# Attention over eight images on one core: transposes of maxima and denominators moved from TensorE to VectorE, the first probability sum to VectorE, key steps to GpSimd

## The chip, the cores and the metric

One Trainium2 chip, one of its cores. The metric is the device time in microseconds of one execution, as the median of three runs.

## What is computed

The reference normalises each of 8 images (1024 pixels, 64 channels, 8 groups), projects it to queries, keys and values, and attends every pixel to every pixel of its image:

```python
xn = group_norm(x, gamma, beta); xf = xn.reshape(8, 1024, 64)
q, k, v = xf @ wq + bq, xf @ wk + bk, xf @ wv + bv
attn = softmax(einsum('bnc,bmc->bnm', q, k) * 64 ** -0.5)
out = einsum('bnm,bmc->bnc', attn, v) @ wp + bp
return (xf + out).reshape(8, 32, 32, 64)
```

## The kernel before

Each engine has its own instruction list, written out by hand; semaphores order them, and an engine that waits holds everything behind it in its list. After a setup that handles image 0 and begins image 1, a loop over `b` = 0 to 6 (image `b` in its attention stage) runs three images at once. `p = b + 1` is the image whose row maxima are being found, `s = b + 2` the one that is normalised and projected, `z = b + 3` the one whose mean and variance are taken. Image 7 has a stretch of its own (`LAST`).

**Scores and probabilities.** Queries and keys are split in a rounded part and a remainder (`q_hi`, `q_lo`, `key_hi`, `key_lo`). The 1024 keys of an image are taken as eight tiles `i` of 128. `score_terms` makes a tile of scores [128 keys, 1024 queries] out of three products and accumulates differences: after the first tile each adds the step from one block of keys to the next, so that the row maximum is subtracted once, at tiles 0 and 1 (`subtract_max`, L740 and L748, from `max_rows`). `keyed` holds the normalised image, its first keys and these steps (`STEPS`, 384 columns, L540 on VectorE and for images 0 and 1 L271 on GpSimd). ScalarE takes the exponential of a tile (`exp_tile`, L417) into `probs[i]`; TensorE multiplies it with the values into `attn` (`weigh_values`, L795). There are two score buffers: tile `i` needs the exponential of tile `i - 2` to be done (`buffer_free`).

**Maxima.** For image `p`, `max_chunk` (L713) makes the scores of 128 queries against all keys in `wide`, one buffer, and VectorE reduces it (`reduce_chunk`, L547) into one column of `chunk_max`. Chunk `j + 1` needs the reduction of chunk `j` (`next_max_chunk`). The eight columns are then turned on TensorE (`transpose_max`, L728), copied by VectorE (`copy_maxT`, L555) to `max_T` [8, 128] and placed by two DMAs of SyncE in two rows of `max_rows` (L231).

**Denominators.** GpSimd adds the eight tiles of probabilities into `prob_sum` in seven additions of [128, 1024] (`sum_probs`, L290); for image 7 VectorE does it (L589). While image `b + 1` is in its attention stage, TensorE sums them over the partitions with a matrix of ones (`denominators`, L803, into `misc`), ScalarE copies the result (`copy_den`, L430), TensorE turns it (`turn_denominators`, two matmuls, L810), VectorE inverts (L560). `project_outcome` (L818) and VectorE's `divide` (L566) and `finish` (L578) end the image, SyncE stores it.

**The order around the change.** In a loop pass TensorE runs: chunk 0, tiles 0 and 1, chunk 1, tiles 2 and 3, chunk 2, values of tiles 0 and 1, mean of `z`, denominators of `b - 1`, chunk 3, tiles 4 and 5, chunk 4, turning of the denominators, values 2 and 3, chunk 5, tiles 6 and 7, chunk 6, values 4 and 5, chunk 7, projection and turning of image `s` (L700, L706), variance (L694), turning of the maxima, values 6 and 7, projection of the outcome of `b - 1`. VectorE's list has the reductions of the eight chunks, with everything else between them. GpSimd's has seven sums, `rstd_of(z)` (L263) and `split_keys(s)` (L278). ScalarE's has, between exponentials, `copy_attn` (L424), `gain_of` (L357), `normalise` (L376, L379), `sum_squares`, and at the end `round_keys` (L406, waits for the key steps), `round_q` (L364), `copy_values` (L410). In pass 0 `rstd_of(2)` stands behind the sum of tile 3 in GpSimd's list, and ScalarE's `gain_of(2)` and `normalise(2)` stand ahead of the exponential of tile 5.

Of the kernel before, what the change touches and what calls it, by code (L numbers as in the profile page):

```python
# [6 lines left out]
def attention_block(nc, bp, beta, packed_in, x_turned, out):  # L7
    fp32 = mybir.dt.float32
    fp32r = mybir.dt.float32r
    ALU = mybir.AluOpType  # L10
# [10 lines left out]
    ROWS = P // DEN_TILES  # L21
    SCALE = float(C) ** -0.5
    EPS = 1e-5
    RING = 3
    SUMS = T - 1
# [10 lines left out]
    with ctx:  # L36
# [44 lines left out]
        chunk_max = sb("chunk_max", [P, BATCH, T])  # L81
# [10 lines left out]
        max_T = [sb(f"max_T{u}", [T, P], fp32r) for u in range(2)]  # L92
# [4 lines left out]
        den_rows = [sb(f"den_rows{u}", [P, PIXELS // DEN_TILES]) for u in range(2)]  # L97
# [66 lines left out]
        first_step_done = sem("first_step_done")  # L164
# [7 lines left out]
        maxT_made = sem("maxT_made")  # L172
        maxT_copied = sem("maxT_copied")
# [5 lines left out]
        attn_copied = sem("attn_copied")  # L179
        sum_done = sem("sum_done")  # L180
        last_sum_done = sem("last_sum_done")
        den_made = sem("den_made")
        den_copied = sem("den_copied")
# [36 lines left out]
        def _(sp):  # L220
# [3 lines left out]
            def place_max(p):  # L224
                sp.wait_ge(maxT_copied, p)
                if p <= 2:
                    sp.wait_ge(rows_cleared, 2)
                else:
                    sp.wait_ge(scores_made, T * (p - 1))
                for row in (0, C):  # L230
                    sp.dma_start(max_rows[p % 2][row:row + 1, :].bitcast(fp32).rearrange("o (t q) -> o t q", t=T),  # L231
                                 max_T[p % 2][:, :].bitcast(fp32)).then_inc(max_placed[p % 2], DMA)
# [27 lines left out]
        def _(pool):  # L260
# [5 lines left out]
            def first_steps(s):  # L266
# [4 lines left out]
                nc.gpsimd.tensor_tensor(keyed[s][:, STEPS], keyed[s][:, 0:HALF - P], keyed[s][:, P:HALF],  # L271
                                        ALU.subtract).then_inc(first_step_done, 1)
# [8 lines left out]
            def sum_probs(b, i):  # L281
                pool.wait_ge(exp_done, T * b + i + 1)
                if i == 1:
                    if b >= 2:
                        pool.wait_ge(den_made, b - 1)
                    so_far = probs[0]
                else:
                    pool.wait_ge(sum_done, SUMS * b + i - 1)
                    so_far = prob_sum[b % 2]
                nc.gpsimd.tensor_tensor(prob_sum[b % 2][:, :], so_far[:, :], probs[i][:, :],  # L290
# [9 lines left out]
            first_steps(0)  # L300
# [7 lines left out]
            for j in range(T - 1):  # L308
                pool.wait_ge(max_done, j + 1)
                nc.gpsimd.tensor_tensor(diag_max[:, j * P:(j + 1) * P], identity,  # L310
                                        chunk_max[:, 0, j:j + 1].to_broadcast([P, P]), ALU.mult).then_inc(diag_done, 1)
            first_steps(1)
# [5 lines left out]
            for b in range(LAST):  # L318
                s, z = b + 2, b + 3
                for i in range(1, T):  # L320
# [3 lines left out]
                if exists(z):  # L324
                    rstd_of(z)
# [4 lines left out]
        def _(act):  # L330
# [7 lines left out]
            def copy_mean(z):  # L338
                act.wait_ge(mean_made, max(z, 3) + 1)
                if z > 3:  # L340
                    act.wait_ge(den_made, z - 3)
                nc.scalar.copy(minus_mean[:, z:z + 1],
                               misc[:, SECOND_MEAN_COL if z == 2 else MEAN_COL]).then_inc(mean_done, 1)

            def sum_squares(z):
                if z < 2:
                    act.wait_ge(first_mean_done, z + 1)
                else:
                    act.wait_ge(mean_done, z - 1)
# [17 lines left out]
            def normalise(s):  # L367
                if s == 1:
                    act.wait_ge(first_mean_done, 2)
                else:  # L370
                    act.wait_ge(mean_done, s - 1)
# [26 lines left out]
            def round_keys(s):  # L398
                act.wait_ge(first_key_done, s + 1)
                if s < 2:  # L400
                    act.wait_ge(first_step_done, s + 1)
                else:
                    act.wait_ge(step_done, s - 1)
# [8 lines left out]
            def exp_tile(b, i):  # L412
                act.wait_ge(scores_made, T * b + i + 1)
                if b > 0:
                    act.wait_ge(pv_done, T * (b - 1) + i + 1)
                    act.wait_ge(sum_done, SUMS * (b - 1) + max(i, 1))
# [8 lines left out]

            def copy_den(b, made_in):
                act.wait_ge(den_made, b + 1)
                if b >= 2:
                    act.wait_ge(den_turned, b - 1)
                nc.scalar.copy(den_rows[b % 2][:, :], made_in[:, 0:PIXELS // DEN_TILES]).then_inc(den_copied, 1)  # L430
# [19 lines left out]
            for x_half in range(2):  # L450
# [18 lines left out]
                                 scale=chunk_max[:, 0, T - 1:T]).then_inc(last_diag_done, 1)  # L469

            for b in range(BATCH):
                s, z = b + 2, b + 3
                if b > 0:
                    copy_attn(b - 1)
                exp_tile(b, 0)
# [4 lines left out]
                if b > 0 and exists(s):  # L480
                    gain_of(s)
                exp_tile(b, 3)
                if b == 0:
                    copy_mean(2)
                    sum_squares(2)
                if exists(z):
                    copy_mean(z)
                if b > 0:
                    copy_den(b - 1, misc)
                    if exists(s):  # L490
                        normalise(s)
# [19 lines left out]
            copy_den(LAST, wide)  # L511
# [6 lines left out]
        def _(dve):  # L518
# [4 lines left out]

            def add_bias(s, made_in):
# [3 lines left out]
                nc.vector.tensor_tensor(pixels(residual[s][:, :]), pixels(made_in), per_channel(bias_out[:, :]),  # L528
                                        ALU.add).then_inc(residual_done, 1)

# [7 lines left out]
            def key_steps(s):  # L538
                dve.wait_ge(xn_done, s)
                nc.vector.tensor_tensor(keyed[s % 2][:, STEPS], keyed[s % 2][:, 0:HALF - P], keyed[s % 2][:, P:HALF],  # L540
                                        ALU.subtract).then_inc(step_done, 1)

# [6 lines left out]
            def copy_maxT(p):  # L549
                dve.wait_ge(maxT_made, p)  # L550
                if exists(p + 2):
                    dve.wait_ge(var_made, p + 3)
                if p >= 3:
                    dve.wait_ge(max_placed[p % 2], 2 * DMA * ((p - 1) // 2))
                nc.vector.tensor_copy(max_T[p % 2][:, :], misc[0:T, 0:P]).then_inc(maxT_copied, 1)  # L555

            def invert(b, made_in):
# [519 lines left out]
```

## Time and profile before

| | |
|---|---|
| median of 3 runs | 191.43 us (191.23 to 191.71) |
| the profiled execution | 191.25 us, of which the span from first to last instruction is 189.4 us |
| TensorE matmul busy | 180.3 us, 95% |
| GpSimd busy | 142.2 us, 75% |
| VectorE busy | 120.6 us, 64% |
| ScalarE busy | 116.7 us, 62% |
| mean granted TensorE clock | 0.982 |

Busy shares are averages over the whole span. The chain that ended last is the list, in order of time, of what each instruction was released by, followed back from the end; a name with "x12" in it is a run of twelve instructions. The timeline lists an engine's instructions with their start, and in brackets how long the engine had been idle and who released it. PEld is TensorE's loading of weights, which runs ahead of the matmuls.

### The profile page before, as it was taken

The page shows a single profiled execution, that of the slowest core. Times are in us where ns is not written, and L with a number is a line of the kernel's source. Part 1 is how long each engine was busy: PE and PEld are TensorE (multiplying, and loading weights), DVE is VectorE, ACT ScalarE, POOL GpSimd, SP SyncE. Part 2 cuts the span into 40 slices and gives each one's busy share as a digit, 9 for nine tenths or more (in the row PEclk, how much of TensorE's full clock was granted, in tenths as well). Part 3 has the DMA queues.
Part 4 walks back from the last instruction along what each step waited for, and adds up shares of the span by engine and source line. Part 5 has one row for each costly group of instructions (what it writes and reads, how often), then busy time and mean ns, then how long its engine had stood idle before and what let it go on. Part 6 is the DMA issues. An engine that isn't in the chain of part 4 may idle for free.

```text
span 189.4 us, 3125 instructions
## 1 busy us (share of the span) xinstructions
PE 180.3 (95%) x1170; PEld 93.2 (49%) x1170; DVE 120.6 (64%) x156; ACT 116.7 (62%) x194; POOL 142.2 (75%) x85
## 2 busy tenths in 40 slices
PE   7976989899999999999999999999999999999992
PEld 7844445445443655446444644456443644444442
DVE  3369476477476775768565856577576846519753
ACT  3585486785795497836786489647664546157511
POOL 4188759897899978997999979997999699960000
PEclk9996699999999999999999999999999999999999
DMA  5550000000000010001000010001000010001002
GB/s 125 197 205 0 0 3 0 2 0 5 0 0 0 3 59 2 0 4 54 3 3 2 2 55 3 0 2 55 3 0 0 6 55 0 0 2 59 0 22 91
DMA packets 3262, 4.84 MB, mean 26 GB/s; under 512 B 704, under 2 KB 1328, under 8 KB 3248
## 3 DMA queue, kind: packets, MB, share of 16 engines
q1 hardware_dynamic: 3248, 4.65, 7.0%
q8 instruction: 9, 0.15, 0.3%
q14 instruction: 5, 0.04, 0.1%
HBM read 2.49 MB, written 2.10 MB: 24 GB/s over the span
## 4 chain that ended last, share of the span: by engine, by line
PE 84%; DVE 5%; POOL 4%; ACT 2%; issue 1%; DMA 1%; SPq 0%; DVEq 0%; POOLq 0%; ACTq 0%
PE attn L795 27%; PE scores L740 26%; PE wide L713 10%; POOL prob_sum L290 4%; PE scores L700 3%; PE misc L818 3%; PE scores L824 3%; DVE chunk_max L547 3%; PE misc L803 2%; PE scores L706 2%; ACT probs L417 2%; PE misc L810 1%; PE misc L728 1%; DMA max_rows<-max_T 1%; PE attn L700 1%
## 5 line engine op out<-in xcount | busy, mean ns | idle before, releaser
L290 POOL TENSOR_TENSOR prob_sum<-prob_sum,probs 128x1024 f32<-128x1024 f32 x42 | 100.6, 2394 | 6.3 <-POOL prob_sum L290 0.5
L547 DVE TENSOR_REDUCE chunk_max<-wide 128x1 f32<-128x1024 f32 x60 | 73.4, 1223 | 43.5 <-PE wide L713 43.0
L417 ACT ACTIVATE probs<-scores 128x1024 f32<-128x1024 f32 x64 | 63.0, 1020 | 19.9 <-PE scores L740 18.8
L795 PE MATMUL attn<-probs,values 128*64 128x512 f32 x256 | 62.0, 605 | 0.0
L713 PE MATMUL wide<-k_hi,q_hi 64*128 64x512 f32 x120 | 29.9, 494 | 2.1 <-DVE chunk_max L547 2.1
L795 PEld LDWEIGHTS attn<-probs,values 128*64 128x64 f32 x256 | 15.5, 136 | 26.6 <-issue 22.1
L740 PE MATMUL scores<-q_hi,key_hi 64*128 64x512 f32 x128 | 27.7, 429 | 0.8 <-ACT probs L417 0.6
L740 PE MATMUL scores<-q_lo,key_hi 64*128 64x512 f32 x128 | 25.6, 394 | 0.0
L740 PE MATMUL scores<-q_hi,key_lo 64*128 64x512 f32 x128 | 25.5, 394 | 0.0
L290 POOL TENSOR_TENSOR prob_sum<-probs 128x1024 f32<-128x1024 f32 x7 | 16.7, 2384 | 10.5 <-ACT probs L417 10.5
L713 PEld LDWEIGHTS wide<-k_hi,q_hi 64*128 64x128 f32 x120 | 11.5, 187 | 24.8 <-DVE chunk_max L547 15.1
L740 PEld LDWEIGHTS scores<-q_hi,key_hi 64*128 64x128 f32 x128 | 12.3, 188 | 8.6 <-ACT probs L417 6.6
L364 ACT ACTIVATE q_hi<-scores,bias_q 128x512 fp32r<-128x512 f32 x13 | 8.3, 684 | 10.1 <-PE scores L700 10.1
L740 PEld LDWEIGHTS scores<-q_lo,key_hi 64*128 64x128 f32 x128 | 12.2, 187 | 2.8
L740 PEld LDWEIGHTS scores<-q_hi,key_lo 64*128 64x128 f32 x128 | 12.4, 189 | 2.0
L424 ACT COPY attn_T<-attn 128x512 f32<-128x512 f32 x7 | 4.1, 585 | 12.8 <-PE attn L795 12.8
L278 POOL TENSOR_TENSOR key_lo<-keyed,key_hi 128x512 fp32r<-128x512 f32 x8 | 10.3, 1289 | 0.8 <-ACT key_hi L406 0.8
L566 DVE TENSOR_TENSOR misc<-misc,inv_den 128x512 f32<-128x512 f32 x7 | 4.9, 699 | 7.5 <-PE misc L818 7.5
L818 PEld LDWEIGHTS misc<-w_vp,attn_T 128*64 128x64 f32 x112 | 6.5, 137 | 3.8 <-issue 3.8
L534 DVE SCALAR_TENSOR_TENSOR q_lo<-scores,bias_q,q_hi 128x512 fp32r<-128x512 f32 x12 | 8.3, 729 | 0.0
L589 DVE TENSOR_TENSOR prob_sum<-prob_sum,probs 128x1024 f32<-128x1024 f32 x6 | 7.3, 1218 | 1.1 <-ACT probs L417 0.7
L263 POOL TENSOR_TENSOR rstd<-var_eps,minus_half 128x1 f32<-128x1 f32 x8 | 4.4, 549 | 4.7 <-DVE var_eps L521 4.7
(123 smaller groups left out, 180.3 us busy)
## 6 DMA issues: line engine op xcount, KB each, us to landing
x_T<-in_x_turned_dram SPq DMA_DIRECT2D x8, 256.0 KB, 6.8
out_dram<-y_out SPq DMA_DIRECT2D x7, 256.0 KB, 2.0
out_dram<-y_out SPq DMA_DIRECT2D x2, 128.0 KB, 1.8
max_rows<-max_T SPq DMA_DIRECT2D x14, 4.0 KB
packed<-in_packed_dram SPq DMA_DIRECT2D x1, 192.0 KB, 4.0
packed<-in_packed_dram SPq DMA_DIRECT2D x1, 130.5 KB, 2.5
bp_all<-in_bp_dram SPq DMA_DIRECT2D x1, 32.0 KB, 4.6
beta_all<-in_beta_dram SPq DMA_DIRECT2D x1, 32.0 KB, 6.3
```

The lines of the kernel that those rows point to most:

```text
L278: nc.gpsimd.tensor_tensor(key_lo[s % RING][:, :], keyed[s % 2][:, KEYS], key_hi[s % RING][:, :].bitcast(fp32), ALU.subtract).then_inc(key_ ...
L290: nc.gpsimd.tensor_tensor(prob_sum[b % 2][:, :], so_far[:, :], probs[i][:, :], ALU.add).then_inc(sum_done, 1)
L364: nc.scalar.activation(q_hi[s % RING][:, half], made_in, ACT.Identity, bias=bias_q[:, 0:1]).then_inc(q_hi_done, 1)
L417: nc.scalar.activation(probs[i][:, :], scores[flip_of(b, i)][:, :], ACT.Exp, scale=SCALE).then_inc(exp_done, 1)
L534: nc.vector.scalar_tensor_tensor(q_lo[s % RING][:, half], made_in, bias_q[:, 0:1], q_hi[s % RING][:, half].bitcast(fp32), ALU.add, ALU.sub ...
L547: nc.vector.reduce_max(chunk_max[:, p, j:j + 1], made_in[:, :], AX.X).then_inc(max_done, 1)
L589: nc.vector.tensor_tensor(prob_sum[b % 2][:, :], so_far[:, :], probs[i][:, :], ALU.add).then_inc(last_sum_done, 1)
L700: product = nc.tensor.matmul(to[x_half], w_qk[rows, :], keyed[s % 2][rows, 0:HALF], start=True, stop=True)
L713: product = nc.tensor.matmul(to[:, half], q_hi[p % RING][rows, chunk], k_hi[p % 2][rows, :], start=True, stop=True)
L740: product = nc.tensor.matmul(scores[flip][:, half], weights, queries[rows, half], start=(tt == 0 and term == 0), stop=(final and term == t ...
L795: product = nc.tensor.matmul(attn[x_half * C:(x_half + 1) * C, :], values[b][:, t * C:(t + 1) * C], probs[i][:, x_half * HALF:(x_half + 1) ...
L818: product = nc.tensor.matmul(misc[cols, tt * P:(tt + 1) * P], attn_T[b % 2][:, queries], w_vp[:, :], start=True, stop=True)
```

## The change

Six things are done.

1. `transpose_max` and `copy_maxT` go. `chunk_max` is widened to 32 columns per image (zeroed once, in the setup, by a memset of 128x256) and `turn_max` turns it with four VectorE transposes of 32x32 straight into `max_T`.
2. `turn_denominators` on TensorE and `copy_den` on ScalarE go. The denominators' matmuls read `prob_sum` in a pattern of 8 runs of 32 columns, and one VectorE transpose of 128x256, out of PSUM, into `den_T`, does the turning.
3. The first addition of each image, tiles 0 and 1, moves from GpSimd to VectorE (`sum_pair`), behind the reduction of chunk 2. GpSimd keeps six.
4. The key steps of images 2 to 7 move from VectorE to GpSimd: in pass 0 behind the sum of tile 6, in later passes ahead of the first sum. `rstd_of(z)` moves ahead of the sum of tile 7.
5. The copies of the means move from ScalarE to VectorE (`copy_means`), behind `sum_pair`; `turn_denominators` and `invert` follow them, ahead of the reduction of chunk 3.
6. On ScalarE `gain_of(s)` and `normalise(s)` move, in passes 1 to 5, from between exponentials 2 to 4 to right behind `copy_attn`, ahead of exponential 0.

```diff
-    SUMS = T - 1
+    SUMS = T - 2
-        chunk_max = sb("chunk_max", [P, BATCH, T])
+        chunk_max = sb("chunk_max", [P, BATCH, SQUARE], fp32r)
...
             def sum_probs(b, i):
                 pool.wait_ge(exp_done, T * b + i + 1)
-                if i == 1:
...
+                if i == 2:
+                    pool.wait_ge(pair_sum_done, b + 1)
                 else:
-                    pool.wait_ge(sum_done, SUMS * b + i - 1)
+                    pool.wait_ge(sum_done, SUMS * b + i - 2)
...
             for b in range(LAST):
                 s, z = b + 2, b + 3
-                for i in range(1, T):
+                if b > 0 and exists(s):
+                    key_steps(s)
+                for i in range(2, T):
                     sum_probs(b, i)
                     if b == 0 and i == 3:
                         rstd_of(2)
-                if exists(z):
-                    rstd_of(z)
+                    if b == 0 and i == T - 2:
+                        key_steps(s)
+                    if exists(z) and i == T - 2:
+                        rstd_of(z)
...
                 if b > 0:
                     copy_attn(b - 1)
+                    if exists(s):
+                        gain_of(s)
+                        normalise(s)
                 exp_tile(b, 0)
...
-            def copy_maxT(p):
-                dve.wait_ge(maxT_made, p)
...
+            def turn_max(p):
+                dve.wait_ge(max_done, T * p + T)
...
+                for g in range(DEN_TILES):
+                    part = slice(g * SQUARE, (g + 1) * SQUARE)
+                    nc.vector.transpose(max_T[p % 2][:, part], chunk_max[part, p, :].bitcast(fp32)).then_inc(max_turned, 1)
+
+            def turn_denominators(b, made_in):
+                dve.wait_ge(den_made, b + 1)
+                nc.vector.transpose(den_T[b % 2][:, :], made_in[:, 0:PIXELS // DEN_TILES]).then_inc(den_turned, 1)
...
                 reduce_chunk(p, 1, wide)
                 reduce_chunk(p, 2, wide)
+                sum_pair(b)
+                if exists(z):
+                    copy_means(b)
+                if b > 0:
+                    turn_denominators(b - 1, misc)
+                    invert(b - 1)
                 reduce_chunk(p, 3, wide)
                 reduce_chunk(p, 4, wide)
...
-                if b > 0:
-                    turn_denominators(b - 1, misc)
                 weigh_values(b, 2)
...
-                transpose_max(p)
                 weigh_values(b, 6)
```

Two engines' lists show the moves. The first place is GpSimd, pass 0, from the second split of keys of the setup on; before (`keyed` is the key steps, `key_lo` the split of keys):

```order
L278 TENSOR_TENSOR key_lo<-keyed,key_hi 128x512 [waits key_hi_done]
L290 TENSOR_TENSOR prob_sum<-probs 128x1024 [waits exp_done]
L290 TENSOR_TENSOR prob_sum<-prob_sum,probs 128x1024 [waits sum_done,exp_done] x2
L263 TENSOR_TENSOR rstd<-var_eps,minus_half 128x1 [waits var_eps_done]
L290 TENSOR_TENSOR prob_sum<-prob_sum,probs 128x1024 [waits sum_done,exp_done] x4
L263 TENSOR_TENSOR rstd<-var_eps,minus_half 128x1 [waits var_eps_done]
L278 TENSOR_TENSOR key_lo<-keyed,key_hi 128x512 [waits key_hi_done]
```

and with the change:

```order
L278 TENSOR_TENSOR key_lo<-keyed,key_hi 128x512 [waits key_hi_done]
L287 TENSOR_TENSOR prob_sum<-prob_sum,probs 128x1024 [waits pair_sum_done,exp_done]
L287 TENSOR_TENSOR prob_sum<-prob_sum,probs 128x1024 [waits sum_done,exp_done]
L263 TENSOR_TENSOR rstd<-var_eps,minus_half 128x1 [waits var_eps_done]
L287 TENSOR_TENSOR prob_sum<-prob_sum,probs 128x1024 [waits sum_done,exp_done] x3
L271 TENSOR_TENSOR keyed<-keyed 128x384 [waits xn_done]
L263 TENSOR_TENSOR rstd<-var_eps,minus_half 128x1 [waits var_eps_done]
L287 TENSOR_TENSOR prob_sum<-prob_sum,probs 128x1024 [waits sum_done,exp_done]
L278 TENSOR_TENSOR key_lo<-keyed,key_hi 128x512 [waits key_hi_done]
```

The first sum left waits for VectorE's pair, and the key steps of image 2 stand behind five of the six sums.

The second place is VectorE, pass 1, from the reduction of chunk 0 to the variance; before:

```order
L566 TENSOR_TENSOR misc<-misc,inv_den 128x512 [waits inv_done,y_made]
L547 TENSOR_REDUCE chunk_max<-wide 128x1 [waits chunk_made]
L578 TENSOR_TENSOR y_out<-misc,residual 128x512 [waits residual_done,y_mul_done]
L547 TENSOR_REDUCE chunk_max<-wide 128x1 [waits chunk_made] x4
L560 RECIPROCAL inv_den<-misc 128x4x2 [waits den_turned]
L540 TENSOR_TENSOR keyed<-keyed 128x384 [waits xn_done]
L547 TENSOR_REDUCE chunk_max<-wide 128x1 [waits chunk_made] x3
L555 CAST max_T<-misc 8x128 [waits max_placed0,var_made,maxT_made]
L521 TENSOR_SCALAR var_eps<-misc 128x1 [waits var_made]
```

and with the change:

```order
L563 TENSOR_TENSOR misc<-misc,inv_den 128x512 [waits inv_done,y_made]
L540 TENSOR_REDUCE chunk_max<-wide 128x1 [waits chunk_made]
L575 TENSOR_TENSOR y_out<-misc,residual 128x512 [waits residual_done,y_mul_done]
L540 TENSOR_REDUCE chunk_max<-wide 128x1 [waits chunk_made] x2
L526 TENSOR_TENSOR prob_sum<-probs 128x1024 [waits den_made,exp_done]
L512 COPY minus_mean<-misc 128x1 [waits den_made]
L552 STREAM_TRANSPOSE den_T<-misc 128x256 [waits den_made]
L556 RECIPROCAL inv_den<-den_T 128x2x4 [waits den_turned]
L540 TENSOR_REDUCE chunk_max<-wide 128x1 [waits chunk_made] x5
L548 STREAM_TRANSPOSE max_T<-chunk_max 32x32 [waits max_placed0,max_done]
L548 STREAM_TRANSPOSE max_T<-chunk_max 32x32 x3
L502 TENSOR_SCALAR var_eps<-misc 128x1 [waits var_made]
```

Between the reductions of chunks 2 and 3 there was nothing and now stand four instructions, of which three wait for the denominators; the one that divides two reductions later is gone from there.

## Rows read from the trace of the kernel before

**Rows 1.** The page, chain that ended last, by engine
```profile
PE 84%; DVE 5%; POOL 4%; ACT 2%; issue 1%; DMA 1%; SPq 0%; DVEq 0%; POOLq 0%; ACTq 0%
```
**Rows 2.** The chain in order of time: start us, length us, what
```profile
95.34 0.37 PE misc L810 x2
...
115.69 0.42 PE wide L713 x2
116.12 0.37 PE misc L810 x2
...
124.47 0.32 PE misc L728 x2
```
**Rows 3.** Timeline of VectorE in pass 4: start us, length us, operation, [idle before, releaser]
```profile
111.42 1.23 DVE L547 TENSOR_REDUCE chunk_max<-wide 128x1 f32<-128x1024 f32 x1 [0.86 <-PE wide L713]
114.34 1.23 DVE L547 TENSOR_REDUCE chunk_max<-wide 128x1 f32<-128x1024 f32 x1 [1.70 <-PE wide L713]
...
117.30 0.20 DVE L560 RECIPROCAL inv_den<-misc 128x8 f32<-128x8 f32 x1
```
**Rows 4.** Timeline of the weight loads, chunk 4 of pass 4
```profile
115.62 0.19 PEld L713 LDWEIGHTS wide<-k_hi,q_hi 64*128 64x128 f32 x2 [0.37 <-DVE chunk_max L547]
```
**Rows 5.** Groups by line: busy us, mean ns of one, idle before
```profile
L589 DVE TENSOR_TENSOR prob_sum<-prob_sum,probs 128x1024 f32<-128x1024 f32 x6 | 7.3, 1218 | 1.1 <-ACT probs L417 0.7
L566 DVE TENSOR_TENSOR misc<-misc,inv_den 128x512 f32<-128x512 f32 x7 | 4.9, 699 | 7.5 <-PE misc L818 7.5
L271 POOL TENSOR_TENSOR keyed<-keyed 128x384 f32<-128x384 f32 x2 | 2.0, 996 | 0.0
L555 DVE CAST max_T<-misc 8x128 fp32r<-8x128 f32 x7 | 2.0, 279 | 4.5 <-PE misc L728 4.5
```
**Rows 6.** Timeline of VectorE, pass 0, reduction of chunk 2
```profile
27.98 1.22 DVE L547 TENSOR_REDUCE chunk_max<-wide 128x1 f32<-128x1024 f32 x1 [0.60 <-PE wide L713]
```
**Rows 7.** Timeline of GpSimd, pass 0, and its six later sums in pass 4
```profile
28.44 4.88 POOL L290 TENSOR_TENSOR prob_sum<-prob_sum,probs 128x1024 f32<-128x1024 f32 x2
33.64 0.55 POOL L263 TENSOR_TENSOR rstd<-var_eps,minus_half 128x1 f32<-128x1 f32 x1 [0.32 <-DVE var_eps L521]
...
36.75 7.66 POOL L290 TENSOR_TENSOR prob_sum<-prob_sum,probs 128x1024 f32<-128x1024 f32 x3 [0.24 <-ACT probs L417]
...
112.72 15.08 POOL L290 TENSOR_TENSOR prob_sum<-prob_sum,probs 128x1024 f32<-128x1024 f32 x6
```
**Rows 8.** Timeline of ScalarE, pass 0, and exponential 0 of pass 4
```profile
34.22 0.29 ACT L357 ACTIVATE gain_col<-rstd,packed 128x1 f32<-128x1 f32 x1 [1.35 <-POOL rstd L263]
...
35.68 1.00 ACT L417 ACTIVATE probs<-scores 128x1024 f32<-128x1024 f32 x1
...
39.77 0.63 ACT L406 CAST key_hi<-keyed 128x512 fp32r<-128x512 f32 x1
41.20 1.26 ACT L364 ACTIVATE q_hi<-scores,bias_q 128x512 fp32r<-128x512 f32 x2 [0.81 <-PE scores L700]
...
108.14 1.98 ACT L417 ACTIVATE probs<-scores 128x1024 f32<-128x1024 f32 x2 [1.64 <-PE scores L740]
```
**Rows 9.** The chain, end of pass 0: the split of q and the residual on VectorE, then tile 0
```profile
42.56 1.32 DVE q_lo L534 x2
43.88 0.61 DVE residual L528
44.62 2.11 PE scores L740 x16
```
**Rows 10.** Timeline of the weight loads, chunk 5 of pass 6
```profile
158.77 0.19 PEld L713 LDWEIGHTS wide<-k_hi,q_hi 64*128 64x128 f32 x2 [0.83 <-DVE chunk_max L547]
```
**Rows 11.** The chain, image 7
```profile
176.54 0.37 PE misc L810 x2
```
**Rows 12.** Stretches: us; busy us (x instructions) of each engine; granted clock; DMA
```profile
12.25:15.75 3.50, 1.49 (x6) 0.59 (x6) 3.50 (x5) 3.31 (x8) 3.50 (x3) 0.99 0.03 9
15.75:22.50 6.75, 6.17 (x19) 3.25 (x21) 4.71 (x5) 2.94 (x7) 4.88 (x10) 0.50 0.00 0
```

More of the change, by code:

```diff
@@ L91, in attention_block @@
         key_lo = [sb(f"key_lo{u}", [P, HALF], fp32r) for u in range(RING)]
-        max_T = [sb(f"max_T{u}", [T, P], fp32r) for u in range(2)]
+        max_T = [sb(f"max_T{u}", [SQUARE, P]) for u in range(2)]
         max_rows = [sb(f"max_rows{u}", [P, PIXELS], fp32r) for u in range(2)]
@@ L96, in attention_block @@
         attn_T = [sb(f"attn_T{u}", [P, HALF]) for u in range(2)]
-        den_rows = [sb(f"den_rows{u}", [P, PIXELS // DEN_TILES]) for u in range(2)]
+        den_T = [sb(f"den_T{u}", [P, PIXELS // DEN_TILES]) for u in range(2)]
         y_out = [sb(f"y_out{u}", [P, T * C]) for u in range(2)]
@@ L336, in sum_turned @@
                                      accum_out=sum_T[:, z:z + 1]).then_inc(sum_T_done, 1)
[L338 to L343, printed above, removed]
             def sum_squares(z):
@@ L399, in round_keys @@
                 act.wait_ge(first_key_done, s + 1)
[L400 to L403, printed above, removed]
+                act.wait_ge(step_done, s + 1)
                 if s >= RING:
@@ L522, in add_eps, with copy_means @@
                                         ALU.add).then_inc(var_eps_done, 1)
+            def copy_means(b):
+                if b == 0:
+                    dve.wait_ge(mean_made, 4)
+                    first, count = 2, 2
+                else:
+                    dve.wait_ge(den_made, b)
+                    first, count = b + 3, 1
+                nc.vector.tensor_copy(minus_mean[:, first:first + count],
+                                      misc[:, 2 * P:2 * P + count]).then_inc(mean_done, 1)
             def add_bias(s, made_in):
@@ L529, in add_bias, with sum_pair @@
                                         ALU.add).then_inc(residual_done, 1)
+            def sum_pair(b):
+                dve.wait_ge(exp_done, T * b + 2)
+                if b >= 2:
+                    dve.wait_ge(den_made, b - 1)
+                nc.vector.tensor_tensor(prob_sum[b % 2][:, :], probs[0][:, :], probs[1][:, :],
+                                        ALU.add).then_inc(pair_sum_done, 1)
             def split_q(s, x_half, made_in):
@@ L664, in _ @@
             finish(b - 2)
-            for i in range(1, 5):
+            sum_pair(b)
+            for i in range(2, 5):
                 sum_last(b, i)
-            invert(b - 1, misc)
+            turn_denominators(b - 1, misc)
+            invert(b - 1)
             for i in range(5, T):
@@ L800, in denominators @@
             def denominators(b, term, to):
-                n = PIXELS // DEN_TILES
+                queries = term[:, :].rearrange("p (t g q) -> p g t q", t=T, g=DEN_TILES)
                 for g in range(DEN_TILES):
-                    product = nc.tensor.matmul(to[g * ROWS:(g + 1) * ROWS, 0:n], ones[:, 0:ROWS],
-                                               term[:, g * n:(g + 1) * n], start=True, stop=True)
+                    product = nc.tensor.matmul(to[g * ROWS:(g + 1) * ROWS, 0:PIXELS // DEN_TILES], ones[:, 0:ROWS],
+                                               queries[:, g], start=True, stop=True)
                 product.then_inc(den_made, 1)
-            def turn_denominators(b, to):
-                pe.wait_ge(den_copied, b + 1)
-                for k in range(2):
-                    turned = nc.tensor.transpose(to[:, k * P:(k + 1) * P], den_rows[b % 2][:, k * P:(k + 1) * P], identity)
-                turned.then_inc(den_turned, 1)
             def project_outcome(b):
```

125 lines of the change are left out of this document (43 added, 82 removed).

## The prediction

> **What bounds the kernel now.** I read the chain that ended last first: 84% of it is TensorE [rows 1]. In order of time it shows that passes 1 to 5 are one unbroken run of matmuls, the same every 20.78 us (the turning of the denominators starts at 95.34 and again at 116.12 us) [rows 2]. So an instruction taken out of TensorE's list there is worth its time, unless the next one then waits. The timelines of the other engines tell where it would. Two couplings are tight. The weights of chunk 4 are loaded at 115.62, and the reduction of chunk 3, which must be done first, ends at 114.34 + 1.23 = 115.57 [rows 3, 4]: no slack. And pass 0 isn't a TensorE run: the chain there goes through GpSimd's first three sums, `rstd_of(2)`, `gain_of`, `normalise` and exponential 5, of which GpSimd's part ends at 33.64 + 0.55 us [rows 7, 8].
>
> **TensorE's savings, passes 1 to 5.** The turning of the maxima goes: 0.32 us [rows 2]. Nothing replaces it on TensorE, and the values of tile 6 are ready. The turning of the denominators goes: 0.37 us [rows 2]. The denominators' matmuls keep their number and columns; I cost their new pattern at nothing.
>
> **What is given back at chunk 4.** The denominators are done 0.43 us (chunk 3, as the row at 115.69 has it for chunk 4) before the reduction of chunk 3 starts at 114.34, so near 113.9 [rows 2, 3]. `sum_pair` does not matter here: the reduction of chunk 2 ends at 112.65, the pair takes 1.22 us and ends at 113.8 [rows 3, 5]. Then come the copy of the mean, the transpose of 128x256 and the reciprocal, each waiting for something just made. The transpose has no row. Bounds: a PSUM copy of 128 columns, 0.28 us, and a PSUM operation over 512 columns, 0.70 us [rows 5]; linear between them, 256 columns are 0.42 us, which I take, since 256 lies between the two. With the copy at 0.1 us (an estimate: one column), and the reciprocal's 0.20 us, of which the next instruction overlaps 0.1 [rows 3], the reduction of chunk 3 starts at 114.56 instead of 114.34. Chunk 4 waits 0.22 us longer (bounds 0.1 and 0.5), so this part saves 0.15 and not 0.37. Reductions 4 to 7 keep their slack or shift along.
>
> The Trainium skill (VectorE: DVE Perf Modes, "The three transpose paths") gives 311 ns for a VectorE transpose of 128x128 in bf16; adding 128 columns at one per cycle would make about 0.44 us, an estimate by that page, and the sum would be the same.
>
> Together 0.32 + 0.15 = 0.47 us a pass, five passes: **-2.3 us**. The first reductions on VectorE lose nothing, because the key steps are gone there.
>
> **Is GpSimd fast enough in these passes?** One sum takes 15.08 / 6 = 2.5 us from start to start [rows 7]. The first now waits for the pair, at 113.8; five sums end at 126.4, `rstd_of` (0.55) at 126.95, and `gain_of` to the exponential after `normalise` is 35.68 - 34.22 = 1.46 us [rows 8]: exponential 0 of the next pass can start at 128.4. It started at 108.14 in this pass [rows 8], so this loop takes 20.3 us; TensorE's takes 20.78 - 0.47 = 20.3. They tie. I count no loss, but there is no room, and anything slower here is paid. The key steps (1.0 us) [rows 5] lie ahead of the pair, where GpSimd waits anyway.
>
> **Pass 0: the loss.** Before, the sums began with exponential 1, and GpSimd had done three by 28.44 + 4.88 = 33.3 us [rows 7]. Now the first addition is behind the reduction of chunk 2 on VectorE, which ends at 29.2 [rows 6]; with 1.22 us [rows 5] it is done at 30.35. Two sums (4.88) end at 35.3, `rstd_of(2)` at 35.8 instead of 34.2. `gain_of` starts 1.6 us later, so does exponential 5 (37.3 instead of 35.68 [rows 8]), and tile 7, which needs its buffer, with it. Sum 4 ends at 38.1. Sum 5 waits for exponential 5, at 38.3; sums 5 and 6 take 4.9 and end at 43.25 (three took 7.66 [rows 7]). Only then come the key steps of image 2: 1.0 us, 44.25. `round_keys(2)` on ScalarE waits for them; it ran at 39.77 [rows 8]. Queued behind it are `round_q`, `copy_values`, `copy_attn`, now also `gain_of` and `normalise`, and exponential 0; VectorE waits for them with `split_q` and the residual, and TensorE with chunk 0 and tile 0 of pass 1. From 44.27: 0.6 for the keys, 0.63 for half of q (1.26 / 2) [rows 8], 1.32 and 0.61 for VectorE's split and residual and the 0.14 before tile 0 [rows 9], and some 0.1 us of handing over: tile 0 starts at 47.7 instead of 44.62 [rows 9]. ScalarE reaches exponential 0 at about 48.4, before tile 0 is complete, so it adds nothing. **+3.1 us.** A bound from below is the stall of tile 7 alone, +1.6, if the stall of `round_keys` was absorbed; from above +3.6, if `normalise` came too late as well. I take +3.1: each term of it is a duration in a row, and TensorE has nothing else to do in between.
>
> **The end.** In pass 6 the turning of the denominators was free already, since chunk 5 waited 0.83 us for the reduction of chunk 4 [rows 10]; here VectorE's four instructions cost 0.2 us. The four transposes of 32x32 take the place of the TensorE turn and a copy of 0.28 us [rows 5], and no longer wait for tiles 0 and 1. I put them at 0.1 to 0.18 us each, an estimate, since the copy of 128 columns takes 0.28; they end within 0.1 us of where the copy did. Sum for pass 6: 0 to +0.2, I take +0.1. By the Trainium skill (VectorE: DVE Perf Modes, "Two Vector instructions with no wait between them") each of them, starting in another quarter of the partitions, is held until the one before has finished; by that rule they are at the upper price. No row shows it. In image 7 one turning leaves TensorE's list: **-0.37** [rows 11]. The last one was beside ScalarE's copy of the outcome and saves nothing.
>
> **Sum.** 3.1 - 2.3 + 0.1 - 0.4 = +0.5 us on the profiled execution's 191.25 gives 191.7. The median of the runs was 0.18 above it, so I forecast **191.9 us**: no change that can be measured, with a lean to slower. A measurement of this kernel can tell about 0.3% from nothing, that is under 190.86 or over 192.0.
>
> **Rivals.**
>
> *TensorE's clock falls in pass 0* (slower). The granted clock fell to 0.50, the lower of its two levels (1.2 GHz), from 15.75 to 22.5 us, after 3.5 us in which TensorE was busy for 1.49 [rows 12]. In the changed kernel TensorE is idle before tile 7 for 1.6 us longer than it was, and in the 2 us or so before tile 0 at 47.7 it has one chunk to do: two stretches about as thin as that one. It decides if either brings the clock down. Then 6.75 us run at half speed, which cost up to 3.4 us where TensorE is the bound, less where other waits cover it; I take 2.5: 194.4 us. For it: the row. Against: elsewhere short gaps did nothing.
>
> *VectorE's block before chunk 3 is dear, or GpSimd's loop is late* (slower). At 0.70 us for the transpose, or 0.25 us more in the loop that ties, each of the passes 1 to 6 loses 0.25 us: 193.4 us. It decides from a transpose of 0.45 us on, or from a sum of 2.6 us.
>
> *The late start is absorbed* (faster). If only tile 7's stall is left of pass 0's loss (+1.6 instead of +3.1), the kernel takes 190.4 us. For it: TensorE saves in every later pass, and ScalarE had 0.8 us idle before `round_q` [rows 8]. Against: the key steps cannot be ready before 44 us, whatever TensorE does.
>
> *The change doesn't do what it says:* not likely; the lists show the moves.
>
> **How the numbers follow.** The forecast's case has 0.42, and lies from 191.0 to 192.6 by its own bounds: of it 0.24 is within 0.3%, 0.14 slower, 0.04 faster. Clock 0.24, dear block or loop 0.14: slower. Absorbed 0.18: faster mostly, 0.02 of it no change. The rest, 0.02, is no change. Faster 0.20, same 0.28, slower 0.52. The range reaches down to 190.3 for the absorbed start and up to 194.6 for the clock.
>
> **What would show it.** Per pass: chunk 4's weights wait for the reduction of chunk 3, and the period is 20.3. Pass 0: `rstd_of(2)` ends near 35.8, key steps of image 2 near 44.2, and tile 0 of pass 1 starts near 47.7. Granted clock: 1.00 from 35 to 55 us, or else the first rival. The prediction is wrong if the period is not between 20.2 and 20.5, or if tile 0 of pass 1 starts before 46.5.

## The result and the profile after

The changed kernel takes **193.36 us** (median of 20 runs, 191.48 to 194.67); the kernel before, run beside it, 191.81 us (20 runs). The ratio is 1.0071, with a 95% interval of 1.0049 to 1.0093: slower by 0.7%, some 1.4 us. Medians, here and below, are over all runs of a kernel, while the ratios leave out slow runs (over 1.5% above the fastest run of their kernel). The profiled execution took 193.99 us, with a span of 192.2 us against 189.4.

The page of the changed kernel: busy time, granted clock in 40 slices, the chain by engine, and the group of GpSimd's sums (busy us, mean ns of one, idle before).

```profile
PE 177.5 (92%) x1140; PEld 93.6 (49%) x1140; DVE 132.5 (69%) x192; ACT 114.6 (60%) x180; POOL 130.3 (68%) x84
...
PEclk9995899999699999999999999999999999999999
...
PE 69%; DVE 15%; POOL 6%; ACT 3%; DMA 2%; issue 2%; SPq 1%; DVEq 0%; ACTq 0%; POOLq 0%
...
L287 POOL TENSOR_TENSOR prob_sum<-prob_sum,probs 128x1024 f32<-128x1024 f32 x42 | 99.7, 2375 | 32.5 <-DVE prob_sum L526 28.3
```

TensorE's share of the chain fell from 84% [rows 1] to 69%. VectorE has tripled its own: in each of the passes 1 to 6 the chain now leaves TensorE at the denominators. GpSimd is idle 28.3 us behind `sum_pair`. The clock row has a 6 in its eleventh slice, behind pass 0.

**Pass 0.** The chain from the reduction of chunk 2 to the first scores of pass 1 (start us, length us, what):

```profile
28.08 1.22 DVE chunk_max L540
29.31 1.15 DVE prob_sum L526
...
30.59 2.40 POOL prob_sum L287
...
35.47 0.52 POOL rstd L263
...
37.47 1.01 ACT probs L411
...
41.08 2.36 POOL prob_sum L287
43.44 0.96 POOL keyed L271
...
44.48 0.62 ACT key_hi L397
...
45.72 1.41 DVE q_lo L532 x2
47.13 0.61 DVE residual L519
...
47.88 3.69 PE scores L735 x15
```

Not one matmul is in it from 29.3 to 47.9 us: GpSimd's sums, the key steps behind them, and what waits for those set the time. Tile 0 starts at 47.88 instead of 44.62, and the run of scores that follows takes 3.69 us, where [rows 9] have 2.11. The stretches say why (us; busy us (x instructions) of PE, PEld, DVE, ACT, POOL; granted clock; DMA share, GB/s):

```profile
35.00:40.00 5.00, 2.71 (x19) 1.54 (x20) 1.47 (x2) 3.84 (x8) 4.74 (x4) 1.00 0.01 2
40.00:45.00 5.00, 5.00 (x28) 1.98 (x24) 3.64 (x8) 2.20 (x3) 4.86 (x5) 1.00 0.01 2
45.00:50.00 5.00, 3.15 (x16) 2.16 (x14) 3.14 (x4) 3.65 (x9) 4.46 (x3) 0.80 0.02 5
50.00:55.00 5.00, 4.82 (x30) 3.05 (x28) 2.33 (x2) 4.31 (x6) 0.00 (x0) 0.86 0.00 0
```

TensorE was busy for 2.71 us from 35 to 40 (tile 7 waits 2.29 us for exponential 5) and for 3.15 from 45 to 50; then the granted clock, between its two levels of 2.4 and 1.2 GHz, shows a mean of 0.80 and 0.86, which is 3.4 us at the lower level ((0.20 + 0.14) x 5 / 0.5). The kernel before has 4.40 and 5.00 us busy in these stretches, and 1.00 throughout.

**A pass of the steady part.** VectorE's timeline of pass 1 (in brackets: idle before, releaser), and below it the weights of chunk 4:

```profile
55.04 1.22 DVE L526 TENSOR_TENSOR prob_sum<-probs 128x1024 f32<-128x1024 f32 x1
56.42 0.16 DVE L512 COPY minus_mean<-misc 128x1 f32<-128x1 f32 x1 [0.16 <-PE misc L798]
56.50 0.44 DVE L552 STREAM_TRANSPOSE den_T<-misc 128x256 f32<-128x256 f32 x1
56.97 0.20 DVE L556 RECIPROCAL inv_den<-den_T 128x8 f32<-128x8 f32 x1
57.09 1.18 DVE L540 TENSOR_REDUCE chunk_max<-wide 128x1 fp32r<-128x1024 f32 x1
```
```profile
58.33 0.18 PEld L713 LDWEIGHTS wide<-k_hi,q_hi 64*128 64x128 f32 x2 [0.59 <-DVE chunk_max L540]
```

VectorE stood ready when the denominators came (0.16 us idle), and the three instructions move the reduction of chunk 3 to 0.67 us behind it. Chunk 4 starts in the chain at 58.33, 78.63, 99.51, 119.79, 139.94 and 160.01, so the period is 20.30 us in pass 1, against 20.78 [rows 2]. In the last two of these five periods both kernels are quicker: 20.15 and 20.07 us here, 20.70 and 20.62 in the kernel before. Pass 2 is the exception, 20.88 us. The chain there, from the reduction of chunk 7:

```profile
85.60 1.24 DVE chunk_max L540
...
86.86 0.20 DVE max_T L548
...
87.08 0.20 DVE max_T L548
...
87.78 0.65 SPq L231
...
88.47 2.78 DMA max_rows<-max_T
...
91.29 1.43 PE scores L735 x10
```

That placing of the maxima took 2.78 us. In pass 6 the same transfer takes 1.76. The transposes, 0.23 us from start to start, come behind the reduction of chunk 7, so the transfer is issued with less time to spare: the last of them ends 2.4 us before tile 0 of the next pass starts, and the copy ended 2.9 us before it in the kernel before.

**Where the 2.8 us of span lie**, by chain positions of both profiles:

| stretch | forecast | measured |
|---|---|---|
| to the start of tile 0, pass 1 (44.62, now 47.88) | +3.1 | +3.26, of it 0.12 in the setup already |
| first scores of pass 1 (2.11, now 3.69) | 0 | +1.58 |
| from there to chunk 4 of pass 1 | +0.22 | +0.11 |
| five periods, chunk 4 to chunk 4 | -2.35 | -1.95 (-2.55 without the late transfer, 20.88 - 20.28 = 0.60) |
| chunk 4 of pass 6 to the scores of image 7 | -0.12 | +0.15 |
| image 7 | -0.37 | -0.35 |
| sum | +0.5 | +2.8 |

The forecast's column puts the give-back where it falls: +0.22 at chunk 4 of pass 1, no longer there at the end of pass 6. The profiled execution is 0.6 us above the median of its kernel, and that of the kernel before (191.25 us) is 0.6 below its own: the table is about 2.8 us of span, and the medians differ by 1.55.

### The profile page after: what moved, and what is told of

Read it like the earlier page. It is cut to its first block, busy times and chain, and to the rows that moved or that the text cites. A ratio compares the mean times of both kernels' runs of the same rounds, so it can differ in the third digit from the quotient of the medians.

```text
span 192.2 us, 3069 instructions
## 1 busy us (share of the span) xinstructions
PE 177.5 (92%) x1140; PEld 93.6 (49%) x1140; DVE 132.5 (69%) x192; ACT 114.6 (60%) x180; POOL 130.3 (68%) x84
## 4 chain that ended last, share of the span: by engine, by line
PE 69%; DVE 15%; POOL 6%; ACT 3%; DMA 2%; issue 2%; SPq 1%; DVEq 0%; ACTq 0%; POOLq 0%
PE attn L790 24%; PE scores L735 21%; DVE chunk_max L540 9%; PE wide L713 9%; POOL prob_sum L287 5%; PE scores L813 3%; PE misc L807 3%; DMA max_rows<-max_T 2%; PE scores L700 2%; PE misc L798 2%; DVE den_T L552 1%; PE scores L706 1%; ACT probs L411 1%; ACT q_hi L358 1%; DVE max_T L548 1%
## 5 line engine op out<-in xcount | busy, mean ns | idle before, releaser
L287 POOL TENSOR_TENSOR prob_sum<-prob_sum,probs 128x1024 f32<-128x1024 f32 x42 | 99.7, 2375 | 32.5 <-DVE prob_sum L526 28.3
L540 DVE TENSOR_REDUCE chunk_max<-wide 128x1 fp32r<-128x1024 f32 x60 | 73.1, 1219 | 37.9 <-PE wide L713 37.4
L735 PE MATMUL scores<-q_lo,key_hi 64*128 64x512 f32 x128 | 26.3, 402 | 0.0
L735 PE MATMUL scores<-q_hi,key_lo 64*128 64x512 f32 x128 | 26.3, 402 | 0.0
L735 PEld LDWEIGHTS scores<-q_lo,key_hi 64*128 64x128 f32 x128 | 12.8, 191 | 2.7
L526 DVE TENSOR_TENSOR prob_sum<-probs 128x1024 f32<-128x1024 f32 x8 | 9.7, 1216 | 0.0
L346 ACT ACTIVATE unused<-x_T,minus_mean 128x512 f32<-128x512 f32 x8 | 5.7, 716 | 5.2 <-DVE minus_mean L596 3.2
L271 POOL TENSOR_TENSOR keyed<-keyed 128x384 f32<-128x384 f32 x8 | 8.0, 1004 | 0.3 <-ACT keyed L373 0.3
```

The lines of the kernel that those rows point to most:

```text
L271: nc.gpsimd.tensor_tensor(keyed[s % 2][:, STEPS], keyed[s % 2][:, 0:HALF - P], keyed[s % 2][:, P:HALF], ALU.subtract).then_inc(step_done, 1)
L287: nc.gpsimd.tensor_tensor(prob_sum[b % 2][:, :], prob_sum[b % 2][:, :], probs[i][:, :], ALU.add).then_inc(sum_done, 1)
L526: nc.vector.tensor_tensor(prob_sum[b % 2][:, :], probs[0][:, :], probs[1][:, :], ALU.add).then_inc(pair_sum_done, 1)
L540: nc.vector.reduce_max(chunk_max[:, p, j:j + 1], made_in[:, :], AX.X).then_inc(max_done, 1)
L735: product = nc.tensor.matmul(scores[flip][:, half], weights, queries[rows, half], start=(tt == 0 and term == 0), stop=(final and term == t ...
```

## The experiments

The theory: pass 0 costs 3.1 us through the waits, and the lower clock behind them something more; all else together gains 2.6. The rivals: the clock costs nothing beside the waits, or the loss lies in the steady passes. The kernel before took 191.75 us beside the first four kernels, and 191.59 beside the last four. Each ratio is to it, with its 95% interval; "the changed kernel" is 1.0071.

### Pass 0 alone, put into the kernel before

```diff
-                for i in range(1, T):
+                for i in range(2 if b == 0 else 1, T):
...
+                    if b == 0 and i == T - 2:
+                        late_steps(s)
+                        rstd_of(z)
...
                 reduce_chunk(p, 2, wide)
+                if b == 0:
+                    dve.wait_ge(exp_done, 2)
+                    nc.vector.tensor_tensor(prob_sum[0][:, :], probs[0][:, :], probs[1][:, :],
+                                            ALU.add).then_inc(sum_done, 1)
...
-                if b == 0:
-                    key_steps(s)
```

> The kernel before, with the change's pass 0 alone: the first addition of image 0 on VectorE behind the reduction of chunk 2, the key steps of image 2 on GpSimd behind the sum of tile 6. If pass 0 makes the loss (theory): rstd of image 2 ends near 36.0, its key steps near 44.4, tile 0 of pass 1 starts near 47.5 us instead of 44.6, and with the clock falling behind it the kernel is 3 to 5 us slower than before. If the loss came from the VectorE transposes or the later passes (rival), this kernel is within 1 us of before.

Measured: 194.65 us, ratio 1.0148 (1.0119 to 1.0177), so +2.8 us (2.3 to 3.4), at the lower end of what was expected. Its profiled execution is not typical: it is the longest of six (196.99 us), with a mean granted clock of 0.956 where the other five have 0.972 to 0.979. So its waits are read here, and not its length. It is 1.1 us later than the changed kernel from the setup on (the reduction of chunk 2 starts at 29.20 and not at 28.08). Apart from that the key steps reach ScalarE, and tile 7 TensorE, as in the changed kernel:

```profile
45.57 0.62 ACT L414 CAST key_hi<-keyed 128x512 fp32r<-128x512 f32 x1 [2.77 <-POOL keyed L276]
46.98 1.26 ACT L372 ACTIVATE q_hi<-scores,bias_q 128x512 fp32r<-128x512 f32 x2 [0.80 <-PE scores L710]
```
```profile
39.63 0.79 PE L750 MATMUL scores<-q_hi,key_hi 64*128 64x512 f32 x2 [2.29 <-ACT probs L425]
```
```profile
35.00:40.00 5.00, 2.71 (x18) 1.45 (x16) 1.22 (x1) 2.73 (x5) 4.74 (x4) 0.92 0.00 2
40.00:45.00 5.00, 5.00 (x16) 1.56 (x14) 1.82 (x2) 2.79 (x5) 4.86 (x3) 0.50 0.00 0
```

In this execution the clock fell right behind the wait of tile 7: 0.50, the lower level, for the whole of 40 to 45 us. The queries then came late from TensorE (`q_hi` waits 0.80 us for them), and tile 0 of pass 1 started at 50.39, where 47.5 was expected. By the times, pass 0 loses by itself what the change loses and more; the rest of the change need not be to blame, and the next experiment shows that it is not.

### Pass 0 as before, in the changed kernel

```diff
+                if b == 0:
+                    pool.wait_ge(exp_done, 2)
+                    nc.gpsimd.tensor_tensor(prob_sum[0][:, :], probs[0][:, :], probs[1][:, :],
+                                            ALU.add).then_inc(pair_sum_done, 1)
...
-                    if b == 0 and i == T - 2:
-                        key_steps(s)
...
-                sum_pair(b)
+                if b > 0:
+                    sum_pair(b)
...
                 reduce_chunk(p, 5, wide)
+                if b == 0:
+                    key_steps_here(s)
```

> The changed kernel with pass 0 as it was: all seven additions of image 0 on GpSimd, the key steps of image 2 on VectorE; everything else of the change stays. Theory: tile 0 of pass 1 starts near 44.7, the clock stays at 1.00 behind it, the later passes keep their 20.3 us, and the kernel is 2.0 to 3.0 us faster than before. Rival (transposes or later passes make the loss): slower than before by 0.5 us or more, or no difference.

Measured: **189.03 us**, ratio 0.9863 (0.9831 to 0.9894), so 2.6 us below the kernel before, as expected, and about 4.0 below the changed one (1.0071 - 0.9863 = 2.1%). TensorE's timeline, tile 0 of pass 1, and GpSimd's sums of passes 3 and 4:

```profile
44.22 0.50 PE L745 MATMUL scores<-q_hi,key_hi 64*128 64x512 f32 x2 [0.47 <-DVE residual L521]
```
```profile
92.76 12.45 POOL L287 TENSOR_TENSOR prob_sum<-prob_sum,probs 128x1024 f32<-128x1024 f32 x5 [2.79 <-DVE prob_sum L528]
...
113.07 12.43 POOL L287 TENSOR_TENSOR prob_sum<-prob_sum,probs 128x1024 f32<-128x1024 f32 x5 [2.78 <-DVE prob_sum L528]
```

The period is 20.31 us, that of the changed kernel, and the clock is 1.00 from 30 to 55 us. The whole loss was in pass 0.

### Only the key steps of image 2 back on VectorE

```diff
-                    if b == 0 and i == T - 2:
-                        key_steps(s)
...
                 reduce_chunk(p, 5, wide)
+                if b == 0:
+                    key_steps_here(s)
```

> The changed kernel with one part undone: the key steps of image 2 are on VectorE behind the reduction of chunk 5, the late pair stays. If the key steps behind five sums are the larger part (theory): round_keys runs near 41.7 instead of 44.5, and tile 0 of pass 1 starts near 46.3 instead of 47.9, which leaves the +1.6 us of tile 7's stall; 1.5 to 3 us faster than the changed kernel, the more if the clock stays up. If only the late pair matters (rival): tile 0 stays at 47.5 or later and the time at 193.4.

Measured: 192.74 us, ratio 1.0035 (1.0008 to 1.0062): 0.7 us below the changed kernel by the ratios, whose intervals meet, and less than was expected. ScalarE's timeline and the stretches:

```profile
41.01 0.63 ACT L395 CAST key_hi<-keyed 128x512 fp32r<-128x512 f32 x1
43.97 1.26 ACT L356 ACTIVATE q_hi<-scores,bias_q 128x512 fp32r<-128x512 f32 x2 [2.33 <-PE scores L705]
```
```profile
35.00:40.00 5.00, 2.71 (x16) 1.45 (x16) 2.51 (x3) 4.39 (x8) 4.74 (x3) 0.83 0.01 2
40.00:45.00 5.00, 5.00 (x22) 1.86 (x22) 3.45 (x6) 2.67 (x5) 2.74 (x2) 0.83 0.00 2
```

The keys are rounded at 41.01 instead of 44.48, but the queries arrive only at 43.97: the wait of tile 7 is as long as ever (2.29 us), and the clock falls behind it, while TensorE has a full list. Tile 0 starts at 47.48, only 0.40 us earlier; the theory had 46.3, and 47.5 was the rival's figure. The late first addition alone, with the clock that falls behind it, is enough to lose most: the ratio is 1.7% above that of the version with pass 0 as before.

### The gaps of TensorE filled

```diff
+                if b == 1 and i == 0:
+                    pe.wait_ge(residual_done, 1)
...
+                    keep_warm(misc, 4)
...
+                if b == 0:
+                    pe.wait_ge(max_done, T * p + 6)
+                    keep_warm(wide, 6)
                 next_tile(b, 7)
...
+                else:
+                    pe.wait_ge(max_done, T * p + T)
+                    keep_warm(wide, 2)
```

> The changed kernel with dummy matmuls of ones into free PSUM in its two idle stretches: six products before tile 7 of pass 0, two before chunk 0 and four before tile 0 of pass 1; no result uses them. If the idle stretches bring the clock down (theory): granted clock 1.00 from 45 to 55 us, tiles 0 and 1 of pass 1 take 2.1 us instead of 3.7, and the kernel is 1 to 1.7 us faster than the changed one, near 192.0, though the dummies may delay tile 0 by 0.2 us. If the clock falls for another reason (rival): it falls as before, and the time is 193.4 or more.

Measured: 191.99 us, ratio 1.0028 (0.9995 to 1.0061), 0.8 us below the changed kernel by the ratios, 1.4 by the medians. The times alone carry this only just: the intervals of the two ratios overlap, and that of their difference, worked out from them, is 0.1 to 1.6 us. The waits stay and the clock does not fall:

```profile
44.44 0.62 ACT L397 CAST key_hi<-keyed 128x512 fp32r<-128x512 f32 x1 [2.80 <-POOL keyed L271]
```
```profile
35.00:40.00 5.00, 4.32 (x31) 2.96 (x32) 1.50 (x2) 3.88 (x8) 4.75 (x4) 1.00 0.00 2
...
45.00:50.00 5.00, 4.85 (x36) 3.50 (x32) 3.13 (x4) 4.43 (x10) 4.46 (x3) 1.00 0.01 2
50.00:55.00 5.00, 5.00 (x38) 2.38 (x38) 3.75 (x5) 3.46 (x6) 0.19 (x1) 1.00 0.00 0
```

GpSimd's first sum of pass 1 starts at 54.81 instead of 56.40, 1.59 us earlier: that is the 1.58 us of the first scores, with the waits of GpSimd, ScalarE and VectorE unchanged. The other executions bear out the clock: its mean was 0.981 or more in 8 of 12 here, and 0.973 or less in 18 of 20 of the changed kernel. So in the profiles the clock is a cost of its own, on top of the waits; how much of it an average execution pays is less sure.

### The denominators' turning off the way of chunk 4

From the version with pass 0 as before (189.03 us), the transpose and the reciprocal move behind the reduction of chunk 6, the copy of the mean behind chunk 3:

```diff
-                if exists(z):
+                elif exists(z):
                     copy_means(b)
-                if b > 0:
-                    turn_denominators(b - 1, misc)
-                    invert(b - 1)
                 reduce_chunk(p, 3, wide)
+                if b > 0 and exists(z):
+                    copy_means(b)
...
                 reduce_chunk(p, 6, wide)
+                if b > 0:
+                    turn_denominators(b - 1, misc)
+                    invert(b - 1)
```

> The kernel of e2 (old pass 0, rest changed) with VectorE's transpose of the denominators and the reciprocal moved, in passes 1 to 6, from between the reductions of chunks 2 and 3 to behind that of chunk 6, and the copy of the mean behind that of chunk 3. Theory: chunk 4 no longer waits 0.27 us more, so TensorE's list would repeat every 20.05 us; but the pair sum is still behind the reduction of chunk 2, and GpSimd's loop through pair, five sums, rstd, gain and normalise takes 20.25, which then binds: only 0 to 0.1 us a pass is won, 188.0 to 189.0 us. Rival (GpSimd's loop doesn't bind): 0.27 a pass, 187.4.

Measured: 188.07 us, ratio 0.9818 (0.9782 to 0.9854), as expected. The period fell from 20.31 to 20.15, and the chain left TensorE:

```profile
82.07 2.36 POOL prob_sum L287
84.44 0.52 POOL rstd L263
...
86.43 0.85 ACT probs L413
...
90.79 1.22 DVE prob_sum L528
...
92.14 2.40 POOL prob_sum L287
```

The rival that the prediction priced as a tie is there: GpSimd's five sums, `rstd_of`, ScalarE's normalising, exponentials 0 and 1, `sum_pair`, and again GpSimd. This loop takes 20.15 us here, and hides under TensorE's 20.3 in the changed kernel.

### The pair one reduction earlier as well

```diff
                 reduce_chunk(p, 1, wide)
-                reduce_chunk(p, 2, wide)
                 if b > 0:
                     sum_pair(b)
-                elif exists(z):
+                reduce_chunk(p, 2, wide)
+                if b == 0:
                     copy_means(b)
```

> e5 with the pair sum moved too, from behind the reduction of chunk 2 to behind that of chunk 1, in passes 1 to 6. Theory: GpSimd's sums start 2 us earlier, neither the loop nor chunk 4 binds, a pass takes 20.05 us, and the kernel is 1.3 to 1.7 us faster than e2: near 187.5, about 2.3% under before. Rival (the block before chunk 3 cost nothing, something else sets 20.3): as e2, 189.0.

Measured: 188.07 us, ratio **0.98** (0.9763 to 0.9836), 2.0% below the kernel before; by the ratio the fastest of all, though not to be told from the one above. The chain is TensorE's again:

```profile
74.44 0.44 PE wide L725 x2
74.88 1.87 PE attn L802 x8
...
94.53 0.43 PE wide L725 x2
```

The period is 20.09 us = 20.78 - 0.32 - 0.37: both turnings are saved whole. The time missed the 187.5 us that were expected. Against the version above only 0.06 us a pass is left to win, 0.3 us in five passes, which these times can't show. The profiles do: here the clock was lower in the setup, tile 0 of pass 1 started at 45.58 against 44.85, and yet the span is 186.7 us against 186.2, so 0.2 us shorter from tile 0 on.

### The price of each turning by itself

Both start from the 189.03 us version. One turns the maxima on TensorE again, with VectorE's copy; the other does the denominators' transpose twice, the first time into a spare buffer.

```diff
+                transpose_max(p)
                 weigh_values(b, 6)
...
+                nc.vector.tensor_copy(max_T[p % 2][0:T, :], misc[0:T, 0:P]).then_inc(max_turned, DEN_TILES)
```

> e2 with the maxima turned as before: one TensorE transpose and a VectorE copy of [8, 128] in place of four VectorE transposes. Theory: 0.32 us more in each of passes 1 to 5, less in pass 6, where four transposes one behind another (0.9 us) end no earlier than turn and copy: 1.3 to 1.7 us slower than e2, near 190.5. Rival (the transposes on VectorE delay the placing of the maxima so much that they win nothing): as e2 or faster.

```diff
+                nc.vector.transpose(den_spare[:, :], made_in[:, 0:PIXELS // DEN_TILES])
                 nc.vector.transpose(den_T[b % 2][:, :], made_in[:, 0:PIXELS // DEN_TILES]).then_inc(den_turned, 1)
```

> e2 with the VectorE transpose of the denominators done twice, once into an unused buffer, at the same place. If chunk 4 has no slack behind the reduction of chunk 3 (theory), each of passes 1 to 6 is longer by one transpose, 0.37 us from start to start: 2.0 to 2.5 us slower than e2, near 191.2. Rival (slack there): under 0.7 us slower than e2.

Measured: 191.01 us, ratio 0.9965 (0.9937 to 0.9993), and 190.93 us, ratio 0.9968 (0.9933 to 1.0002); each about 1.0%, 2.0 us, above the version they start from. Expected were 1.3 to 1.7 us for the first and 2.0 to 2.5 for the second. GpSimd's sums of passes 3 and 4 start at 93.23 and 113.85 in the first, and at 92.88 and 113.52 in the second: periods of 20.62 and 20.64 us, against 20.31. So the maxima's turning costs TensorE 0.31 us a pass (1.55 us in five passes; what more the time shows is within its interval), and time put in ahead of the reduction of chunk 3 is paid nearly one for one. VectorE with the doubled transpose:

```profile
92.98 0.44 DVE L560 STREAM_TRANSPOSE den_spare<-misc 128x256 f32<-128x256 f32 x1
93.34 0.41 DVE L561 STREAM_TRANSPOSE den_T<-misc 128x256 f32<-128x256 f32 x1
93.78 0.21 DVE L565 RECIPROCAL inv_den<-den_T 128x8 f32<-128x8 f32 x1
```

The second transpose adds 0.36 us from start to start, of which the period shows 0.33.

## Why the prediction was right, and where not

The kernel is slower, the outcome with the largest chance (0.52), and 193.36 lies in the range; the likeliest number was 1.5 us too low. Part of this is luck. The forecast's own case (191.0 to 192.6 us) does not hold the measured time, and its likeliest reading was "no change that can be measured". The range reaches that high only for the clock rival, and of the 0.52 for slower 0.38 came from this rival and that of a dear block. By the steps of the prediction:

- **"Pass 0: the loss", +3.1: right, link by link.** `rstd_of(2)` ended at 35.98 (35.8 was forecast), the key steps at 44.39 (44.25), tile 0 started at 47.88 (47.7). All three are late by 0.14 to 0.18, of which 0.12 were there when the pass began.
- **The clock: the step that failed.** The sum counted no slower clock behind pass 0, and the argument against this rival was that "elsewhere short gaps did nothing". The first scores of pass 1 lost 1.58 us, and filling the gaps gave 1.59 us back in the profile. The rival's place was right, the second of its two stretches; it was an addition to the forecast's case and not another case. Its price of 2.5 was too high, since it took 6.75 us at half speed and the low clock lasted 3.4; of the 1.7 us that half speed can cost in that time, 1.58 were paid.
- **TensorE's savings, passes 1 to 5: right.** Period 20.30 in pass 1, 20.3 was forecast; against the kernel before, the periods without the late transfer are 0.46 to 0.55 us shorter, where 0.47 was forecast. The maxima's turning, priced at 0.32, is 0.31 by experiment.
- **"What is given back at chunk 4": right.** The transpose took 0.44 us (0.42 was taken between the bounds of 0.28 and 0.70). Chunk 4's weights waited 0.59 us for the reduction of chunk 3. With the turning moved away, TensorE's period became 20.09, so the give-back is 20.31 - 20.09 = 0.22 us a pass, the number of the forecast. (The forecast's own terms, 113.9 + 0.1 + 0.42 + 0.20 - 0.1, make 114.52 and not 114.56, so 0.18; the copy of the mean took 0.16 us, not 0.1.)
- **"Is GpSimd fast enough": a tie it was,** with 0.15 us of room: 20.15 where 20.3 was worked out. The changed kernel never pays it.
- **The end.** Image 7: -0.35 for -0.37. The four transposes of 32x32 took 0.89 us together, above even the upper price (4 x 0.18 = 0.72). In pass 6 and at its maxima 0.27 us more went than forecast.
- **Not foreseen: the placing of the maxima.** The transposes end later than the copy did relative to tile 0 of the next pass. In one pass of the changed kernel's profile, and in one of the version with pass 0 as before (3.16 us there), the transfer came late enough to stall tile 0: 0.6 us in the changed kernel. At 1.76 us the transfer would have landed in time in pass 2 of the changed kernel, at 90.2 us for a matmul that could start at 90.8. Why those two transfers took longer is not settled; no run was made on it.

By the times, pass 0 with its clock costs 4.0 us, and the rest of the change gains 2.6 us. The forecast had 3.1 and 2.6 (2.3 - 0.1 + 0.4). Pass 0 put into the kernel before cost 2.8 us (2.3 to 3.4). That this is less than 4.0 (3.3 to 4.7 by the same ratios) is not explained.

## What to carry to other kernels

A change that pays in every pass of a loop can lose it all in the first pass, where the pipeline isn't full and another engine sets the pace: follow the chain through that pass for itself, and keep its own order of work there (here 4 us, for a few instructions). Where a new wait leaves TensorE thin, count the clock in addition to the wait, not as a rival to it. And when work moves from a full engine to one with spare time, put it where that engine's next result isn't awaited: the copy of the mean, the transpose and the reciprocal cost 0.22 us a pass ahead of the reduction of chunk 3, and nothing once they stood further back and the pair one reduction earlier.

## What the runs showed of the hardware

- Four VectorE transposes of 32x32, each from another quarter of the partitions, ran strictly one behind the other: 0.20 us each, 0.23 from start to start, 0.89 together. Two transposes of 128x256 that start in the same partitions overlapped (0.44 us long, the next 0.36 behind). The Trainium skill (VectorE: DVE Perf Modes, "Two Vector instructions with no wait between them") holds an instruction whose input starts in another quadrant (a group of 32 partitions) than the last one's until every earlier one has finished; the trace agrees.
- A transpose of 32x32 took 0.20 us, and one of 128x256 out of PSUM, with 32 times the elements, 0.44 us: the small ones are dear for what they turn.
- The granted clock fell behind a stretch in which TensorE was still busy for 2.71 of 5 us, with no single wait over 2.29 us. In the profiles of three kernels with this same stretch it fell at different places: twice right behind it (0.50 from 40 to 45 us in one; 0.83 from 35 to 40 and from 40 to 45 in the other, which is 3.4 us at the lower level), and once only behind a second thin stretch (0.80 from 45 to 50). The first of these executions had a lower mean clock than its five siblings (0.956 against 0.972 to 0.979), so the place or the length can differ between executions of one kernel too.
- The transfer that places the maxima, 4 KB, took 1.76 us in pass 6, and 2.78 and 3.16 us in one pass each of two profiles.
